# Norm sums and the B/C projection in column quarters of TensorE, the inverse root on ScalarE

**Trace summary.** The page is one execution under the profiler, slowest core; times in us unless marked ns, Lnnn a source line. Parts: engine busy times, 40 slices in busy tenths (PEclk is TensorE's granted clock), DMA queues, the critical chain, the costliest instruction groups (busy, mean ns, idle before and its releaser), DMA issues. The chain is left out here.

```text
span 3947.8 us, 37932 instructions
## 1 busy us (share of the span) xinstructions
PE 3575.9 (91%) x11264; PEld 2065.6 (52%) x11264; DVE 3237.4 (82%) x3568; ACT 1867.7 (47%) x2472; POOL 2606.4 (66%) x2057
## 2 busy tenths in 40 slices
PE   7999889999999999899999998889897888687788
PEld 5655545555656455555555554545454444354455
DVE  3435988787899889988999899988998899999832
ACT  3223546546554554546554565456453654353310
POOL 0003876765787778777786878767877889888700
PEclk8999989999999999999999999999998999898899
DMA  6444454644756456455564555536554455444332
GB/s 229 152 139 145 147 168 152 217 155 142 226 158 197 139 176 223 131 182 168 184 202 144 186 183 197 161 121 200 184 162 145 136 167 190 134 142 154 110 126 90
DMA packets 233147, 647.63 MB, mean 164 GB/s; under 512 B 25968, under 2 KB 26224, under 8 KB 223216
## 3 DMA queue, kind: packets, MB, share of 16 engines
q1 hardware_dynamic: 159216, 510.95, 37.6%
q10 hardware_dynamic: 73728, 134.25, 12.8%
HBM read 579.57 MB, written 65.54 MB: 163 GB/s over the span
## 5 line engine op out<-in xcount | busy, mean ns | idle before, releaser
L1085 POOL TENSOR_TENSOR db<-du,Bb 128x512 f32<-128x512 f32 x1024 | 1334.8, 1304 | 986.1 <-DVE decay L968 628.9
L1096 POOL TENSOR_TENSOR y<-y,pr 128x512 f32<-128x512 f32 x1024 | 1351.5, 1320 | 133.4 <-DVE pr L978 133.3
L968 DVE TENSOR_TENSOR_SCAN decay<-decay,db 128x512 f32<-128x512 f32 x1024 | 1251.3, 1222 | 112.8 <-ACT decay L690 105.4
L690 ACT ACTIVATE decay<-delta,aneg 128x512 f32<-128x512 f32 x1024 | 702.5, 690 | 1296.9 <-DVE pr L978 1292.7
L523 PE MATMUL main<-zhi,wunit 128*128 128x512 f32 x2048 | 959.4, 468 | 37.4 <-DVE zlo L912 27.7
L582 PE MATMUL side<-h,wdown 128*128 128x512 f32 x2048 | 926.0, 596 | 10.8 <-DVE res_r L953 8.6
L525 PE MATMUL main<-zhi,wunit 128*128 128x512 f32 x2048 | 807.5, 394 | 0.0
L524 PE MATMUL main<-zlo,wunit 128*128 128x512 f32 x2048 | 807.3, 394 | 0.0
L978 DVE TENSOR_TENSOR pr<-decay,Cb 128x512 f32<-128x512 f32 x1024 | 702.5, 686 | 28.3
L582 PEld LDWEIGHTS side<-h,wdown 128*128 128x128 f32 x2048 | 389.8, 191 | 419.9 <-issue 389.9
L598 PE MATMUL side<-xm,wmam 128*128 128x512 f32 x1024 | 475.9, 611 | 36.1 <-DVE cv L999 27.2
(11 more groups left out here) (75 smaller groups left out, 2380.3 us busy)
## 6 DMA issues: line engine op xcount, KB each, us to landing
wunit<-hl_dram SPq DMA_DIRECT2D x480, 512.0 KB, 3.8
wdown<-down_w_dram SPq DMA_DIRECT2D x256, 256.0 KB, 2.9
Bb<-bc_dram ACTq DMA_DIRECT2D x256, 256.0 KB, 3.9
Cb<-bc_dram ACTq DMA_DIRECT2D x256, 256.0 KB, 5.1
wmam<-mam_w_dram SPq DMA_DIRECT2D x64, 512.0 KB, 4.0
hl_dram<-wunit SPq DMA_DIRECT2D x32, 512.0 KB, 2.9
skip_dram<-skb SPq DMA_DIRECT2D x64, 256.0 KB, 4.1
delta<-skip_dram SPq DMA_DIRECT2D x16, 1024.0 KB, 6.8
```

Source lines behind the costliest of these rows:

```text
L690: nc.scalar.activation(decay[u % BANKS][:], delta[:, e, :], ACT.Exp, scale=aneg[:, e, n:n + 1]).then_inc(sem["decay_ready"], 1)
L968: nc.vector.tensor_tensor_scan(decay[u % BANKS][:], decay[u % BANKS][:], db[u % RING][:], 0.0, ALU.mult, ALU.add).then_inc(sem["state_read ...
L1085: nc.gpsimd.tensor_tensor(db[u % RING][:], du[:, e, :], Bb[m % ROWS][:], ALU.mult).then_inc(sem["input_ready"], 1)
L1096: nc.gpsimd.tensor_tensor(y[:, e, :], y[:, e, :], pr[u % RING][:], ALU.add).then_inc(sem["sum_ready"], 1)
```

**Starting point.**

| what | value |
|---|---|
| time, median of 3 | 3945.5 us (3944.02 to 3954.19) |
| profiled execution, its own time | 3949.53 us |
| its span | 3947.8 us |
| TensorE busy | 3575.9 us, 91% |
| VectorE busy | 3237.4 us, 82% |
| GpSimd busy | 2606.4 us, 66% |
| ScalarE busy | 1867.7 us, 47% |
| mean granted TensorE clock | 0.958 |

**Reference program.**

```python
def layernorm(x, eps=1e-05):
    m = mean(x, axis=-1); v = var(x, axis=-1)
    return (x - m) / sqrt(v + eps)

def ffn(x, w_gate, w_up, w_down):            # 512 -> 2048 -> 512
    h = silu(x @ w_gate) * (x @ w_up)
    return keep_2_largest_of_each_4(h) @ w_down

def attn(x, ...):                            # E, N = 1024, 16
    xn = x * rsqrt(mean(x * x) + EPS) * norm_w
    skip, u = xn @ W_skip.T, xn @ W_in.T
    u = silu(causal_conv_of_4(u) + conv_b)
    delta = softplus(u @ Wd1.T @ Wd2.T + bd2)
    Bt, Ct = u @ WB.T, u @ WC.T              # 16 columns each
    # for each position l, state h is (E, N):
    # h = exp(delta_l * A) * h + (delta_l * u_l) * B_l ;  y_l = sum over N of h * C_l
    return ((y + u * W_D) * silu(skip)) @ W_out.T

x = x + 0.5 * ffn(layernorm(x))
x = x + attn(layernorm(x))
x = x + 0.5 * ffn(layernorm(x))
```

**Patch.** The 1/512 matrix shrinks from 128 to 32 columns. The four matmuls of a norm sum, which added up in one PSUM bank, now each write their own 32 partitions of it. ScalarE copies the bank to SBUF, and one matmul with `pick` (ones in rows 0, 32, 64 and 96) adds the four and spreads the result over all partitions. The B/C projection is treated alike: eight matmuls of 32 columns go to four groups of 32 partitions, two to each, and `fold` adds the groups. ScalarE squares all four channel groups of a norm in one instruction. The inverse root is now exp(-0.5 * ln(v + eps)) on ScalarE; VectorE's epsilon step and its reciprocal are gone. FFN weights have three buffers in place of four. Pauses, starts of the scans, norm spacing and job costs of the plan are set anew.

```diff
-SLOTS = 4
+SLOTS = 3
...
-PAUSES = {0: 8, 47: 8, 480: 15}
+PAUSES = {0: 9, 47: 8, 480: 25}
 LAST_TICKS = 12
 
-LEAD = 7
-
-STARTS = (70, 130, 191, 248, 304, 358, 411, 449, 496)
-
-SLOW = {"dt": 6, "bc": 7, "dl": 8, "first": 10, "du": 11}
+LEAD = 8
+
+STARTS = (72, 130, 193, 249, 305, 359, 404, 448, 507)
+
+SLOW = {"dt": 6, "bc": 6, "dl": 8, "first": 10, "du": 11}
...
-        norms += [(self.norm_m[b], "M", b, 6) for b in range(B)]
+        norms += [(self.norm_m[b], "M", b, LEAD) for b in range(B)]
         norms.sort()
         for (a, *_, span), (b, *_) in zip(norms, norms[1:]):
-            assert a + 6 <= b, (a, b)
+            assert a + LEAD <= b, (a, b)
         self.norms = [(kind, b) for _, kind, b, _ in norms]
         self.norm_of = {key: i for i, key in enumerate(self.norms)}
-        self.inverse_at, self.scale_at = {}, {}
+        self.scale_at = {}
         for i, (tick, kind, b, _) in enumerate(norms):
-            self.jobs_at[tick].append(("mean", i))
-            self.jobs_at[tick + 2].append(("var", i))
-            self.inverse_at[tick + 4] = i
-            self.scale_at[tick + 5] = i
+            self.jobs_at[tick].append(("msum", i))
+            self.jobs_at[tick + 1].append(("mean", i))
+            self.jobs_at[tick + 3].append(("vsum", i))
+            self.jobs_at[tick + 4].append(("var", i))
+            self.scale_at[tick + 6] = i
...
+            self.jobs_at[origin + chain["bc"] + 1].append(("fold", b))
...
-        vector = {"mean": 2.3, "var": 6.5, "down": 0.6, "out": 0.7, "win": 0.6, "in": 2.1}
-        tensor = {"dt": 6.9, "bc": 6.9, "dl": 0.9, "win": 0.7}
+        vector = {"mean": 2.3, "down": 0.6, "out": 0.7, "win": 0.6, "in": 2.1}
+        tensor = {"dt": 6.9, "bc": 1.8, "fold": 0.9, "msum": 0.9, "mean": 0.9, "vsum": 0.9, "var": 0.9, "dl": 0.9, "win": 0.7}
...
-        ones = sb("ones", [P, P])
+        ones = sb("ones", [P, 2 * N])
+        pick = sb("pick", [P, P])
...
-        sq = sb("sq", [P, 2, L])
-        rt, rs = sq[:, 0, :], sq[:, 1, :]
+        sq = sb("sq", [P, KD, L])
+        parts, rt, rs = sq[:, 0, :], sq[:, 1, :], sq[:, 2, :]
...
+            def quarters(key, x):
+
+                bank = side_bank(key)
+                for k in range(KD):
+                    mm = nc.tensor.matmul(bank[2 * N * k:2 * N * (k + 1), :], ones[:], x[:, k, :], start=True, stop=True)
+                    mm.then_inc(sem["quarter_ready" if k < KD - 1 else "side_ready"], 1)
...
+            def sum_squares(key):
+                pe.wait_ge(sem["squares_ready"], key[1] + 1)
+                quarters(key, sq)
+
+            def total(key):
+
                 bank = side_bank(key)
-                for k in range(KD):
-                    mm = nc.tensor.matmul(bank[:], ones[:], x[:, k, :], start=(k == 0), stop=(k == KD - 1))
-                mm.then_inc(sem["side_ready"], 1)
-
-            def variance(key):
-                bank = side_bank(key)
-                pe.wait_ge(sem["squares_ready"], 2 * key[1] + 1)
-                nc.tensor.matmul(bank[:], ones[:], sq[:, 0, :], start=True, stop=False)
-                nc.tensor.matmul(bank[:], ones[:], sq[:, 1, :], start=False, stop=False).then_inc(sem["squares_read"], 1)
-                pe.wait_ge(sem["squares_ready"], 2 * key[1] + 2)
-                nc.tensor.matmul(bank[:], ones[:], sq[:, 0, :], start=False, stop=False)
-                nc.tensor.matmul(bank[:], ones[:], sq[:, 1, :], start=False, stop=True).then_inc(sem["side_ready"], 1)
+                wait_read(pe, ({"mean": "msum", "var": "vsum"}[key[0]], key[1]))
+                nc.tensor.matmul(bank[:], pick[:], parts, start=True, stop=True).then_inc(sem["side_ready"], 1)
...
             def b_and_c(key):
+
                 b = key[1]
                 bank = side_bank(key)
                 for e in range(KE):
-                    mm = nc.tensor.matmul(bank[0:2 * N, :], wbc[:, e, :], u_of(b, e), start=(e == 0), stop=(e == KE - 1))
+                    rows = slice(2 * N * (e % 4), 2 * N * (e % 4 + 1))
+                    mm = nc.tensor.matmul(bank[rows, :], wbc[:, e, :], u_of(b, e), start=(e < 4), stop=(e >= 4))
+                    if KE - 4 <= e < KE - 1:
+                        mm.then_inc(sem["part_ready"], 1)
                 mm.then_inc(sem["side_ready"], 1)
+
+            def fold_parts(key):
+                bank = side_bank(key)
+                wait_read(pe, ("bc", key[1]))
+                nc.tensor.matmul(bank[0:2 * N, :], fold[:], bcp[:], start=True, stop=True).then_inc(sem["side_ready"], 1)
...
-            def squares(i, half):
-                src = xm if plan.norms[i][0] == "M" else zm
-                if half == 0:
-                    wait_read(act, ("mean", i))
-                    if i:
-                        act.wait_ge(sem["scaled"], i)
-                else:
-                    act.wait_ge(sem["squares_read"], i + 1)
-                nc.scalar.activation(sq[:], src[:, 2 * half:2 * half + 2, :], ACT.Square).then_inc(sem["squares_ready"], 1)
-
-            def root(i):
-                wait_read(act, ("var", i))
-                nc.scalar.activation(rt, rt, ACT.Sqrt).then_inc(sem["root_ready"], 1)
+            def copy_quarters(key):
+                kind, i = key
+                wait_job(act, key)
+                act.wait_ge(sem["quarter_ready"], (KD - 1) * (2 * i + (kind == "vsum") + 1))
+                if kind == "msum" and i:
+                    act.wait_ge(sem["scaled"], i)
+                nc.scalar.activation(parts, bank_of(key)[:], ACT.Copy).then_inc(read_of(key), 1)
+
+            def squares(i):
+                wait_read(act, ("mean", i))
+                nc.scalar.activation(sq[:], (xm if plan.norms[i][0] == "M" else zm)[:], ACT.Square).then_inc(sem["squares_ready"], 1)
+
+            def root(key):
+
+                i = key[1]
+                double = plan.norms[i][0] == "M"
+                wait_job(act, key)
+                nc.scalar.activation(rt, bank_of(key)[:], ACT.Ln, bias=eps[:, 1:2] if double else eps[:, 0:1],
+                                     scale=1.0 + EPS if double else 1.0).then_inc(read_of(key), 1)
+                wait_read(act, key)
+                nc.scalar.activation(rs, rt, ACT.Exp, scale=-0.5).then_inc(sem["root_ready"], 1)
...
+            def copy_parts(key):
+                b = key[1]
+                wait_job(act, key)
+                act.wait_ge(sem["part_ready"], 3 * (b + 1))
+                if b:
+                    wait_job(act, ("fold", b - 1))
+                nc.scalar.activation(bcp[:], bank_of(key)[:], ACT.Copy).then_inc(read_of(key), 1)
...
-            def add_eps(key):
-
-                wait_job(dve, key)
-                bank = bank_of(key)
-                if plan.norms[key[1]][0] == "M":
-                    own(nc.vector.tensor_scalar(rt, bank[:], EPS, EPS, ALU.add, ALU.mult))
-                    nc.vector.tensor_tensor(rt, rt, bank[:], ALU.add).then_inc(read_of(key), 1)
-                else:
-                    nc.vector.tensor_scalar(rt, bank[:], EPS, None, ALU.add).then_inc(read_of(key), 1)
-
-            def inverse(i):
-                own(nc.vector.reciprocal(rs, rt))
...
             nc.gpsimd.memset(ones[:], 1.0 / D).then_inc(sem["const_ready"], 1)
+            nc.gpsimd.memset(pick[:], 0.0).then_inc(sem["const_ready"], 1)
+            pool.wait_ge(sem["const_ready"], 2)
+            for k in range(4):
+                nc.gpsimd.memset(pick[2 * N * k:2 * N * k + 1, :], 1.0).then_inc(sem["const_ready"], 1)
+            pool.wait_ge(sem["const_ready"], 6)
+            nc.gpsimd.memset(eps[:, 0:1], EPS).then_inc(sem["const_ready"], 1)
+            nc.gpsimd.memset(eps[:, 1:2], EPS * EPS).then_inc(sem["const_ready"], 1)
...
+            nc.gpsimd.memset(fold[:], 0.0).then_inc(sem["const_ready"], 1)
+            for k in range(4):
+                pool.wait_ge(sem["const_ready"], 13 + k)
+                nc.gpsimd.affine_select(fold[:], fold[:], pattern=[[-1, 2 * N]], compare_op=ALU.not_equal, fill=1.0, base=-2 * N * k,
                                         channel_multiplier=1).then_inc(sem["const_ready"], 1)
```

More of the change, by code:

```diff
@@ L165, in place_projections @@
                 first = max(first + 4, self.project_end[b - 1] + 4, STARTS[b - 1] - 6)
-            while any(abs(first - start) < 6 for start in busy):
+            while any(abs(first - start) < LEAD for start in busy):
                 first += 1
             self.norm_m.append(first)
-            self.project.append(max(first + 6, STARTS[b - 1] + 7) if b else first + 6)
+            self.project.append(max(first + 7, STARTS[b - 1] + 7) if b else first + 7)
             self.project_end.append(self.project[b] + (2 * KE - 1) // self.rate(b))
@@ L278, in build @@
         aneg = sb("aneg", [P, KE, N])
-        ones = sb("ones", [P, P])
+        ones = sb("ones", [P, 2 * N])
+        pick = sb("pick", [P, P])
+        eps = sb("eps", [P, 2])
         res = {name: sb(f"res_{name}", [P, KD, L]) for name in ("g", "r0", "r1")}
@@ L289, in build @@
```

(81 more changed lines are left out.)

**Forecast.** TensorE and VectorE were both taken as near full mid-kernel, VectorE alone later; about 80 us off TensorE and 102 us off VectorE were estimated to give 85 us less, so 3860 us, range 3805 to 3915 us.

**Effect.** The edit saved 3.0% of the run time.

The changed kernel takes 3829.81 us (3827.43 to 3831.39, median of 4) against 3949.85 us (3944.02 to 3955.23, median of 4): 120.0 us less, ratio 0.9696 with a 95% interval of 0.9677 to 0.9714. The forecast was 3860 us with 3805 to 3915.

The account below looks back on a forecast made before the run.

Parts of the forecast that it names:

- Its 85 us: Whole kernel: the predicted time saved by taking work off both TensorE and VectorE, giving 3860 us.
- the parts that were summed: About 80 us off TensorE and 102 us off VectorE, from which 85 us less kernel time was estimated.
- 80 us off TensorE: Norm sums and B/C projection: middle estimate of TensorE time saved by running four quarters side by side.
- 119 for a full overlap: TensorE saving if quarters run side by side: 84 us over 48 norm sums and 35 us over eight B/C batches.
- 39 if only neighbours overlap: TensorE saving if issue in order lets only neighbours overlap: a sum takes five steps of 0.44 us plus 0.88.
- 102 us leave VectorE: Norms: VectorE loses the reciprocals and epsilon steps, 80.3 + 11.1 + 5.5 + 5.5 us.
- the smaller of the two removals: Where both engines bind, most of the smaller of about 80 us (TensorE) and 102 us (VectorE) counts.
- The pause: Before the last FFN: ten further ticks without a product cost little, since scans must be done by then anyway.
- The slower case: Quarters don't overlap, added folds cost TensorE 49 us, and two weight loads ahead leave products waiting; slower given 0.08.
- the 3985 us: Approximate kernel time predicted if quarters don't overlap and products wait for weights.

**Why the prediction was right, and what it missed.**

**What made the kernel faster.** The changed kernel is 120 us faster (3829.8 against 3949.9 us). The main cause is on VectorE: moving the norm's inverse root to ScalarE took 102 us of instructions off VectorE, and dropping the 6.5 that the plan charged for that step lets scans run in the ticks behind each sum of squares. With both undone the kernel took 3929.4 us, 99.6 us more. Parted, the instructions put back alone cost 36.6 us (3866.5 us) and the plan's entry put back alone 51.7 us (3881.6 us); the one put back on top of the other cost 47.8 and 62.9 us, so the entry is the larger part in either order. With the entry alone put back, VectorE ran the same 3272 instructions from the first scan to the last, 2961 us of work, and took 51 us longer over them; its waits for the down projection rose from 231.4 to 266.3 us. The second cause is the four quarters in the array: with the sums serial again and nothing else changed it took 3887.5 us, 57.7 us more. These don't add up freely. With root, entry and serial sums all undone the kernel took 3966.5 us, 136.7 us more, and that is 17 us slower than the kernel before: the added copies and folds, three weight buffers, the wider norm spacing and the new pauses and starts cost about that much together. The 120 us are the 137 less these 17.

**The direction and the range held.** The prediction rested on both engines being near full while scans run, and on removing work from each. Both removals paid. Its 85 us came near partly by luck: with the plan's entry put back and all else as changed, the kernel took 3881.6 us, so the parts that were summed gave 68 us, 17 less than forecast, and the entry, which was not summed, 52 more.

**TensorE: the overlap was undersized.** The prediction took 80 us off TensorE as a middle between 119 for a full overlap and 39 if only neighbours overlap; it feared the latter since a float32 matmul leaves two records that follow each other in their quarter. The quarters overlap nearly in full: B/C's eight matmuls went from 7.05 to 1.92 us, a factor of 3.67. The Trainium skill, "TensorE: Matmul & The Clock Gate", Part 3 (packing small matmuls), gives 2.38 times for three column tiles of 32 columns; this trace agrees with such an overlap, with 3.67 for four groups. By the groups of the trace the norm sums fell from 201.3 us (32.4 + 30.5 + 25.2 for x and 32.7 + 30.8 + 25.0 + 24.7 for the squares) to 107.6 us (10.5 + 9.4 + 7.5, 28.0, and 52.2 for the folds), and B/C from 61.1 to 26.7 us, 128 us together. TensorE's busy time in all fell less, by 84.9 us, or some 68 if 66 matmul records that the trace after lacks are counted in: the groups of the FFN products grew from 2574.2 to 2614.9 us, and why was not tried. Each microsecond was worth less than one of time: with the sums serial again TensorE was busy some 116 us more, and the kernel took 62.1 us more (57.7 with the plan's costs left as changed).

**VectorE: the size was right, the price wrong.** The prediction had 102 us leave VectorE and expected most of the smaller of the two removals where both engines bind and nearly all of VectorE's where it binds alone. The 102 us were worth 36.6 us with the scans placed as now. With the root back on VectorE, its idle time from the first scan to the last fell from 302 to 273 us while its busy time there rose by 58: even where VectorE is 90% busy, half of the work put back falls into gaps. The 36.6 us also hold what ScalarE saves when the root leaves it. With about as much VectorE work added where nothing waits for it (99.9 us busy), on top of the plan's entry, the loss was 25.2 us.

**The placement was not in the sum.** This is the step that the prediction missed. The plan's table is in the diff, and the prediction named the new starts and pauses but gave no time to the missing entry `"var": 6.5`. The old table kept the tick after each sum of squares nearly free of scans (one in 24 such ticks). Of the root's work VectorE did only one or two epsilon steps of 0.69 us there; the reciprocal of 3.34 us came two ticks later, where the plan had no charge for it. From 1373 to 1386 us of the kernel before, VectorE is idle for 3.13 us waiting for the sum, and scans nothing from 1374.1 to 1382.5 us. Timeline of VectorE, kernel before:

```profile
1372.92 1.22 DVE L968 TENSOR_TENSOR_SCAN decay<-decay,db 128x512 f32<-128x512 f32 x1
...
1379.95 0.69 DVE L893 TENSOR_SCALAR sq<-side 128x512 f32<-128x512 f32 x1 [3.13 <-PE side L561]
...
1382.45 1.22 DVE L968 TENSOR_TENSOR_SCAN decay<-decay,db 128x512 f32<-128x512 f32 x1
```

With the entry dropped from the kernel before and no instruction changed, it took 3923.5 in place of 3951.6 us: 28 us of the gain was open to the old kernel. In the changed kernel the entry is worth 52 us. There it moves 62 scans (69 in those ticks against 7), in the kernel before 24 (25 against one); that this is why it is worth more was not tried. This term, and no larger price of the removed work, makes the time lower than the 3860 us that were forecast: without it the kernel took 3881.6 us, and with it 3829.8.

**The pause was read rightly.** Ten more ticks without a product before the last FFN were said to cost little; with 15 in place of 25 the kernel took 3824.6 us, 5 us less (8 by the ratios to the kernel before).

**The slower case did not come.** It needed quarters that run one after the other and products that wait for weights with three buffers. Neither shows: the quarters overlap, and TensorE is idle for 31.4 us ahead of the products, against 37.4 before, and 31.2 of these 31.4 us end when VectorE or ScalarE has done its part. The first half alone would not have made it slower either: with the sums serial and all else as changed the kernel took 3887.5 us, 62 us less than the kernel before, so the 3985 us, for which no sum is given, hold little of what VectorE gains. What three buffers cost alone was not tried; it is inside the 17 us.

What stays open: why the losses overlap by 25 us when sums and root are both undone, and how the 17 us are shared between folds, copies, buffers, norm spacing and the new starts.

**What to carry to other kernels.**

When work is spread by a cost table, a removed step's entry is part of the change: price it apart, by a run with the table alone, since here it was worth more than the instructions it stood for (51.7 against 36.6 us, each put back alone). Before a step is made cheaper, look at whether the plan still reserves time for it and whether the charge stands at the tick where the engine really works. Sums over the partitions and projections of 32 columns can share the array as four column groups, at the price of a copy and a fold: eight matmuls of 7.05 us became 1.92 us and 1.04 us (8.3 us over eight batches) for the fold, with a copy of 0.60 us on ScalarE between them.

**What was not expected of the hardware.**

- Ln and Exp of one root each load a table: 24 loads ahead of Ln and 24 ahead of Exp, 1.28 us each, where the square root before had 24 in all. The Trainium skill, "ScalarE: Activation LUTs", section "Table sets: the hidden batching unit", names a set that holds both and counts one load for the pair; this trace has two, and the measurement decides. Timeline of ScalarE, kernel after:

```profile
1341.16 1.28 ACT L780 ACT_TABLE_LOAD   x1
1342.45 0.69 ACT L780 ACTIVATE sq<-side,eps 128x512 f32<-128x512 f32 x1
1343.16 1.28 ACT L783 ACT_TABLE_LOAD   x1
...
1344.45 0.63 ACT L783 ACTIVATE sq<-sq 128x512 f32<-128x512 f32 x1
1344.99 1.29 ACT L713 ACTIVATE decay<-delta,aneg 128x512 f32<-128x512 f32 x2
```

  The next decay factor comes only behind all of it, at 1344.99 us, and VectorE waits 2.51 us for it:

```profile
1345.70 1.23 DVE L989 TENSOR_TENSOR_SCAN decay<-decay,db 128x512 f32<-128x512 f32 x1 [2.51 <-ACT decay L713]
```

  The loads ahead of the decay itself fell from 201 to 185, so all loads rose only from 430 to 435.
- Weight loads of 32 columns for different column groups stand closely together. Eight of them take 0.16 us in B/C of the kernel after; one of 128 columns takes 0.19 us, and in B/C of the kernel before, with one column group, they begin 0.43 us apart. Timeline of the weight loads, kernel after:

```profile
327.44 0.16 PEld L646 LDWEIGHTS side<-du,wbc 128*32 128x32 f32 x8 [0.76 <-issue]
327.90 0.13 PEld L646 LDWEIGHTS side<-du,wbc 128*32 128x32 f32 x4 [0.30 <-issue]
328.32 0.13 PEld L646 LDWEIGHTS side<-du,wbc 128*32 128x32 f32 x4 [0.30 <-issue]
```

- The multiplication of a norm by its inverse root now and then takes far longer. Its group over 128x2048 has a mean of 2962 ns after, 2564 before and 2311 with the root back on VectorE and the scans placed as in the changed kernel, but the medians are close (2451, 2386 and 2292 ns): in the kernel after two of the sixteen take 5.96 and 5.44 us. The kernel after and then the one with the root back (count, min/median/max ns):

```profile
L927 DVE TENSOR_TENSOR zm<-zm,sq x16: 2281/2451/5962, 25.4 to 3655.5; 128x2048 f32<-128x2048 f32 x16
```

```profile
L942 DVE TENSOR_TENSOR zm<-zm,sq x16: 2291/2292/2600, 27.4 to 3689.8; 128x2048 f32<-128x2048 f32 x16
```

  Over both forms the multiplications take 80.5 us after (47.4 + 33.1) and 58.9 us in that run (37.0 + 21.9), so 22 us of the 102 came back there. Moving the root is not needed for the difference: with the plan's entry alone put back and the same instructions, the mean is 2464 ns, so it goes by what runs beside. In both long cases GpSimd, whose additions and products also read SBUF, works without a gap from before the multiplication begins, and the multiplication ends 2.15 us after GpSimd's last instruction, about the time it takes undisturbed (2.28 us). Timeline of VectorE and of GpSimd around the first:

```profile
2528.99 5.96 DVE L927 TENSOR_TENSOR zm<-zm,sq 128x2048 f32<-128x2048 f32 x1
```

```profile
2530.28 1.30 POOL L1102 TENSOR_TENSOR db<-du,Bb 128x512 f32<-128x512 f32 x1
2531.50 1.30 POOL L1113 TENSOR_TENSOR y<-y,pr 128x512 f32<-128x512 f32 x1
2536.17 1.27 POOL L1102 TENSOR_TENSOR db<-du,Bb 128x512 f32<-128x512 f32 x1 [3.37 <-DVE decay L989]
```

  So the multiplication looks to be held until GpSimd pauses. No run here moved GpSimd's work to test it.
